# The second cross attention: one stream of 64 steps over all four batches in place of a loop over batches

### Which function is being tuned?

```python
def _L1_xattn_ref(x, latents, mask, g_x, b_x, g_l, b_l, Wq, Wkv, Wout, g_o, b_o):
    scale = 64 ** (-0.5)
    xn = layer_norm(x, g_x, b_x)
    ln = layer_norm(latents, g_l, b_l)
    q = jnp.einsum('bnd,de->bne', ln, Wq)                  # 4 x 256 x 1024
    kv_in = jnp.concatenate([xn, ln], axis=1)              # 4 x 512 x 128
    k, v = jnp.split(jnp.einsum('bnd,de->bne', kv_in, Wkv), 2, axis=-1)
    q, k, v = (split_heads(q), split_heads(k), split_heads(v))
    sim = jnp.einsum('bhid,bhjd->bhij', q * scale, k)      # 256 x 512 per head
    full_mask = jnp.concatenate([mask, jnp.ones((b, m), dtype=bool)], axis=1)
    sim = jnp.where(full_mask[:, None, None, :], sim, max_neg)
    attn = jax.nn.softmax(sim, axis=-1)
    out = jnp.einsum('bhij,bhjd->bhid', attn, v)
    out = jnp.einsum('bne,ed->bnd', out.transpose(0, 2, 1, 3).reshape(b, m, 1024), Wout)
    return layer_norm(out, g_o, b_o)
...
x = x + _L1_xattn_ref(ctx_1024, _layernorm(x, axis=-1), mask_BxS2_bf1, ...)
```

### Which lines change?

The loop over batches is gone. One `PairAttention` runs over 64 steps: the 32 pairs of heads of all batches, and for each pair its two query tiles one after the other. K, q and v of a pair are projected between the parts of the steps, four, three and two steps before the pair's first step (K into bank 6, q and then v into bank 7), and copied by ScalarE (K, q) and VectorE (v) into rings of four pairs. The output projection of a step is one matmul, four steps after the step's scores, accumulated in bank 5 over the 16 steps of a batch. The key masks of all four batches are spread over the partitions ahead of the first step. Scores now have one buffer of two banks (`banks=(0, 1, 2, 4)`), and the scores of step s + 1 are issued at the end of step s, after the masking of step s. The layer norm of a batch's result runs within the steps of the next batch. Blank lines and some lines of context are cut from the diff:

```diff
@@ -280,7 +280,7 @@
...
-                        nc.vector.tensor_tensor_reduce(out=net.probs[:, u % 4, c], in0=self.scores(s, u % 2)[:, c], in1=self.mask[:, c],
+                        nc.vector.tensor_tensor_reduce(out=net.probs[:, u % 4, c], in0=self.scores(s, u % 2)[:, c], in1=self.mask(where)[:, c],
...
@@ -851,52 +851,92 @@
 def layer1_attention(net):
     nc = net.nc
-    (cols_ready, mask_ready, mask_spread, mask_copied, tile_ready,
-     act_emptied, dve_emptied, o_ready, dve_link, act_link, var_ready, seed_ready, *att) = net.signals(22)
-    NORM_IN, NORM_OUT = 4, 6
-    emptied = (act_emptied, dve_emptied)
-    w = net.w1
-    tiles, outs = [], []
-    for m in range(0, 8, 2):
-        tiles.append([(i * S, (i + 1) * S, w["q"][:, (m + i) * P:(m + i + 1) * P], net.kv_in[:, S:2 * S]) for i in range(2)])
-        outs.append(net.qT[:, m:m + 2, :])
-    for m in range(8):
-        tiles.append([(0, BANK, w["kv"][:, m * P:(m + 1) * P], net.kv_in[:])])
-        outs.append(net.kT[:, m, :])
-    for t in range(4):
-        for half in range(2):
-            tiles.append([(0, BANK, net.kv_in[:, t * P:(t + 1) * P], w["kv"][:, 1024 + half * BANK:1024 + (half + 1) * BANK])])
-            outs.append(net.v[:, t, half * BANK:(half + 1) * BANK])
-
-    late_counts, counts = evac_counts(len(tiles) - 4), evac_counts(len(tiles))
-    attn = PairAttention(net, [(hp, [(t, 0, 2 * S)]) for t in range(NT) for hp in range(H16 // 2)], net.kmask_all,
-                         lambda hp, j, qt: net.qT[head_rows(j), hp, qt * P:(qt + 1) * P],
-                         lambda hp, j, a, b: net.kT[head_rows(j), hp, a:b],
-                         lambda hp, j, k: net.v[:, k, (2 * hp + j) * DH:(2 * hp + j + 1) * DH],
-                         lambda hp, j, qt: -DH ** -0.5,
-                         lambda hp, segments: net.qT[:, hp, segments[0][0] * P:(segments[0][0] + 1) * P], att)
-    project = OutProjection(net, attn, net.qT, w["o"], 7, o_ready, lambda p: (p % 8, [p // 8]))
+    (dve_link, act_link, mask_spread, mask_copied, k_ready, k_copied, q_ready, q_copied, v_ready, v_copied, o_ready,
+     z_copied, var_ready, seed_ready, *att) = net.signals(24)
+    w, m = net.w1, net.cross1
+    HP, RING, OUT, K, QV = H16 // 2, 4, 5, 6, 7
+    KT = 2 * NT
+    N = B * HP * NT
+    PER = HP * NT
+    LAST = PER + 3
+    attn = PairAttention(net, [(h, [(t, 0, 2 * S)]) for h in range(B * HP) for t in range(NT)], lambda h: net.kmask_all[:, h // HP, :],
+                         lambda h, j, qt: m["q"][head_rows(j), h % RING, qt * P:(qt + 1) * P],
+                         lambda h, j, a, b: m["k"][head_rows(j), h % RING, a:b],
+                         lambda h, j, k: m["v"][:, h % RING, k, j * DH:(j + 1) * DH],
+                         lambda h, j, qt: -DH ** -0.5,
+                         lambda h, segments: m["out"][:, h % RING, segments[0][0] * P:(segments[0][0] + 1) * P], att, banks=(0, 1, 2, 4))
+    first, steps = -4, N + 5
+    def rows(b):
+        return net.z_padded[:, NT + b * NT:NT + (b + 1) * NT, :]
+    def head(s, ahead):
+        h, t = divmod(s + ahead, NT)
+        return h if t == 0 and 0 <= h < B * HP else None
     with nc.Block() as block:
         @block.tensor
         def _(pe):
-            pe.wait_ge(mask_ready, 1)
-            nc.tensor.matmul(net.ps[:, 7, :], net.ones_b[0:1, :], net.kmask[:], start=True, stop=True).then_inc(mask_spread, 1)
-            pe.wait_ge(cols_ready, 1)
+            for b in range(B):
+                if b >= 1:
+                    pe.wait_ge(mask_copied, b)
+                nc.tensor.matmul(net.ps[:, OUT, :], net.ones_b[0:1, :], net.kmask[:, b, :], start=True, stop=True).then_inc(mask_spread, 1)
             pe.wait_ge(net.w1_loaded, net.w1_count)
-            pe_projections(nc, pe, net, tiles, 6, tile_ready, emptied, 4)
-            for which in range(2):
-                pe.wait_ge(emptied[which], late_counts[which])
-            pe.wait_ge(mask_copied, 1)
-
-            def step_done(step):
-                if step == 0:
-                    for which in range(2):
-                        pe.wait_ge(emptied[which], counts[which])
-                project.step_done(nc, pe, step)
-            attn.pe(nc, pe, at_end(step_done))
-            project.finish(nc, pe)
+            def project_k(h):
+                b, hp = divmod(h, HP)
+                if h >= 1:
+                    pe.wait_ge(k_copied, h)
+                nc.tensor.matmul(net.ps[:, K, :], w["kv"][:, hp * P:(hp + 1) * P], net.kv_all[:, b, :], start=True, stop=True).then_inc(k_ready, 1)
+            def project_q(h):
+                b, hp = divmod(h, HP)
+                if h >= 1:
+                    pe.wait_ge(v_copied, h)
+                nc.tensor.matmul(net.ps[:, QV, 0:S], w["q"][:, hp * P:(hp + 1) * P], net.kv_all[:, b, S:2 * S],
+                                 start=True, stop=True).then_inc(q_ready, 1)
+            def project_v(h):
+                b, hp = divmod(h, HP)
+                pe.wait_ge(q_copied, h + 1)
+                for t in range(KT):
+                    last = nc.tensor.matmul(net.ps[:, QV, t * P:(t + 1) * P], net.kv_all[:, b, t * P:(t + 1) * P],
+                                            w["kv"][:, 1024 + hp * P:1024 + (hp + 1) * P], start=True, stop=True)
+                last.then_inc(v_ready, 1)
+            def project_out(p):
+                h, t = divmod(p, NT)
+                b, hp = divmod(h, HP)
+                pe.wait_ge(attn.out_copied, p + 1)
+                if p % PER == 0:
+                    pe.wait_ge(*((z_copied, b) if b >= 1 else (mask_copied, B)))
+                last = nc.tensor.matmul(net.ps[:, OUT, t * P:(t + 1) * P], m["out"][:, h % RING, t * P:(t + 1) * P], w["o"][:, hp, :],
+                                        start=p % PER == 0, stop=p % PER == PER - 1)
+                if p % PER == PER - 1:
+                    last.then_inc(o_ready, 1)
+            def between(s, part):
+                if part == 0 and 0 <= s - 4 < N:
+                    project_out(s - 4)
+                for ahead, at, piece in ((4, 0, project_k), (3, 0, project_q), (2, 2, project_v)):
+                    h = head(s, ahead)
+                    if part == at and h is not None:
+                        piece(h)
+            def before_scores(s):
+                if s % NT == 0:
+                    pe.wait_ge(k_copied, s // NT + 1)
+                    pe.wait_ge(q_copied, s // NT + 1)
+            def before_values(p):
+                if p % NT == 0:
+                    pe.wait_ge(v_copied, p // NT + 1)
+            attn.pe(nc, pe, between, first, steps, before_scores, before_values)
         @block.gpsimd
         def _(pool):
...
@@ -904,37 +944,57 @@
-            nc.scalar.copy(net.kv_in[:], batch_columns(net, net.kv_all)).then_inc(cols_ready, 1)
-            act.wait_ge(mask_spread, 1)
-            nc.scalar.copy(net.kmask_all[:], net.ps[:, 7, :]).then_inc(mask_copied, 1)
-            empty_projections(nc, act, nc.scalar.copy, net, outs, 6, 0, tile_ready, emptied, 4)
-
-            def step_done(step):
-                if step == NORM_IN:
-                    act_rsqrt_seed(nc, act, link, net, NT, var_ready, 1, seed_ready)
-            attn.act(nc, act, at_end(step_done))
+            for b in range(B):
+                act.wait_ge(mask_spread, b + 1)
+                nc.scalar.copy(net.kmask_all[:, b, :], net.ps[:, OUT, :]).then_inc(mask_copied, 1)
+
+            def copy_k(h):
+                act.wait_ge(k_ready, h + 1)
+                nc.scalar.copy(m["k"][:, h % RING, :], net.ps[:, K, :]).then_inc(k_copied, 1)
+
+            def copy_q(h):
+                act.wait_ge(q_ready, h + 1)
+                nc.scalar.copy(m["q"][:, h % RING, :], net.ps[:, QV, 0:S]).then_inc(q_copied, 1)
+
+            def between(s, part):
+                for ahead, at, piece in ((4, 2, copy_k), (3, 2, copy_q)):
+                    h = head(s, ahead)
+                    if part == at and h is not None:
+                        piece(h)
+                b, rest = divmod(s - LAST - 1, PER)
+                if part == 2 and rest == 0 and 0 <= b < B - 1:
+                    act_rsqrt_seed(nc, act, link, net, NT, var_ready, b + 1, seed_ready)
+            attn.act(nc, act, between, first, steps)
-            nc.vector.tensor_copy(net.kmask[0:1, 0:S], batch_columns(net, net.kmask_f)).then_inc(mask_ready, 1)
-            empty_projections(nc, dve, nc.vector.tensor_copy, net, outs, 6, 1, tile_ready, emptied, 4)
-            dve.wait_ge(mask_copied, 1)
-            last_o = lambda t: net.z_padded[:, bass.ds(net.batch * NT + t, 1), :].rearrange("p t d -> p (t d)")
-            last_rows = last_batch_rows(net, net.z_padded)
-
-            def step_done(step):
-                if step == NORM_IN:
-                    dve_stats(nc, link, net, last_o, NT, 1e-5, var_ready)
-                if step == NORM_OUT:
-                    dve_rsqrt(nc, dve, link, net, NT, seed_ready, 1, net.rstd[:, 0:NT])
```

(53 more changed lines are left out.)

### What does the profiler show before the change?

One profiled execution on the slowest core, in us unless ns is written; L12 is line 12 of the kernel. 1 busy time (PEld: TensorE's weight loads), 2 busy tenths in 40 slices (PEclk: granted clock), 3 DMA queues, 4 the chain that ended last, 5 costly groups with the idle time before them and its releaser, 6 DMA issues. The chain is left out here.

```text
span 1231.5 us, 19811 instructions
## 1 busy us (share of the span) xinstructions
PE 1004.0 (82%) x6392; PEld 695.0 (56%) x6392; DVE 746.7 (61%) x2719; ACT 571.9 (46%) x1512; POOL 312.8 (25%) x454
## 2 busy tenths in 40 slices
PE   4888988567877788579999999897999983785698
PEld 3555664334555556346657657575677752574368
DVE  3836648456677776437457366374666579687641
ACT  1735536145666666327446356364333322272322
POOL 0413314245555552004214133042000020000061
PEclk9999989778999999879999899999899997787699
DMA  7000000300000000230000000000000030000000
GB/s 247 2 0 0 0 0 0 119 1 1 1 1 2 1 1 1 79 142 2 2 0 0 0 0 0 0 0 1 1 1 1 1 154 1 0 1 20 1 1 18
DMA packets 14999, 24.63 MB, mean 20 GB/s; under 512 B 2220, under 2 KB 12503, under 8 KB 14168
## 3 DMA queue, kind: packets, MB, share of 16 engines
q1 hardware_dynamic: 14936, 23.86, 5.4%
HBM read 23.33 MB, written 0.52 MB: 19 GB/s over the span
## 5 line engine op out<-in xcount | busy, mean ns | idle before, releaser
L308 POOL TENSOR_SCALAR arena<-arena,recip 128x256 f32<-128x256 f32 (+3 forms) x384 | 198.6, 530 | 520.0 <-DVE recip L268 519.4
L247 ACT ACTIVATE arena<-arena,negmax 128x256 f32<-128x256 f32 (+3 forms) x384 | 208.1, 543 | 101.3 <-DVE negmax L283 100.6
L194 PE MATMUL ps<-ident,arena 128*128 128x128 f32 x960 | 162.1, 290 | 41.9 <-DVE arena L292 21.6
L194 PEld LDWEIGHTS ps<-ident,arena 128*128 128x128 f32 x960 | 106.3, 144 | 111.1 <-issue 62.0
L182 PE MATMUL ps<-arena 64*128 64x256 f32 (+2 forms) x1024 | 135.0, 385 | 6.8 <-DVE negmax L283 5.8
L207 PE MATMUL ps<-arena 128*64 128x128 f32 (+1 forms) x1536 | 137.5, 315 | 0.0
L207 PEld LDWEIGHTS ps<-arena 128*64 128x64 f32 x1536 | 87.3, 139 | 36.0 <-issue 23.0
L283 DVE CUSTOM_DVE_ANT_0 arena<-ps,kmask_all 128x512 f32<-128x512 f32 x128 | 86.9, 689 | 33.0 <-PE ps L182 31.7
L182 PEld LDWEIGHTS ps<-arena 64*128 64x128 f32 x1024 | 84.2, 187 | 38.9 <-issue 16.6
L120 DVE COPY arena<-ps 128x512 f32<-128x512 f32 x64 | 44.3, 692 | 93.8 <-PE ps L112 93.8
L112 PE MATMUL ps<-kv_in,arena 128*128 128x256 f32 (+1 forms) x256 | 88.4, 517 | 14.0 <-DVE kv_in L399 7.4
(11 more groups left out here) (299 smaller groups left out, 1561.3 us busy)
## 6 DMA issues: line engine op xcount, KB each, us to landing
experts<-in_fc SPq DMA_DIRECT2D x1, 2304.0 KB, 9.3
experts<-in_proj SPq DMA_DIRECT2D x1, 2304.0 KB, 13.7
experts<-in_inter SPq DMA_DIRECT2D x1, 2048.0 KB, 8.9
experts<-in_output SPq DMA_DIRECT2D x1, 2048.0 KB, 13.5
arena<-in_L_ffn_wqkv SPq DMA_DIRECT2D x2, 768.0 KB
rows<-in_rows SPq DMA_DIRECT2D x1, 1090.0 KB, 6.4
arena<-in_L_xattn_Wkv SPq DMA_DIRECT2D x1, 1024.0 KB, 7.5
arena<-in_L_ffn_w SPq DMA_DIRECT2D x2, 341.0 KB
```

The costliest lines, as they stand in the source:

```text
L194: last = nc.tensor.transpose(net.ps[:, self.turn_bank + u % 2, dst:dst + P], net.probs[:, u % 4, src:src + P], net.ident[:])
L247: nc.scalar.activation(x, x, ACT.Exp, bias=net.negmax[:, u % 4, i:i + 1], scale=-1.0, accum_out=net.sums[:, u % 4, i:i + 1]).then_inc(self ...
L308: nc.gpsimd.tensor_scalar(x, x, net.recip[:, u % 4, i:i + 1], 1.0, ALU.mult, ALU.mult).then_inc(self.normed, 1)
```

### How long did it take before?

| | |
|---|---|
| median of 3 runs | 1235.23 us (1223.26 to 1236.9) |
| profiled execution, its own time | 1233.24 us |
| span of its profile | 1231.5 us, 19811 instructions |
| busy share of the span | TensorE 82%, VectorE 61%, ScalarE 46%, GpSimd 25% |
| granted TensorE clock, mean over the span | 0.918 of full speed |
| second cross attention, all four batches | from 531 us to 857 us of the span |
| in those 326 us | TensorE busy 307.20 us, VectorE 181.83, ScalarE 169.49, GpSimd 87.85 |

### What did the forecast say?

TensorE bounds the stretch, busy 76.8 of 81.5 us per batch. 32 pairs at 9.46 us (303), start 6, clock 3, filling and draining 6, bank stalls 6 give 324 against 326; taken as -5: 1230 us, range 1215 to 1245.

### What happened to the run time?

Slower: a run takes 2.4% more time than it did.

The changed kernel takes 1260.68 us (median of 4 runs, 1256.49 to 1262.53), the kernel before 1232.14 us (median of 4, 1223.26 to 1236.9). The ratio is 1.0235, with a 95% interval of 1.0167 to 1.0304: slower by 2.35%. The profiled execution took 1259.88 us, its span is 1258.1 us. A lower clock is not the cause: the mean granted clock was 0.920 to 0.924 in the four runs of the changed kernel and 0.918 in the profile of the kernel before.

What follows compares the result with a forecast made beforehand.

Steps and rivals of the forecast that it cites:

- ramps and seams: Per batch in the kernel before: 8 us of 81.5 are overhead, 32 us over four batches; only ramps, drains and barriers can be saved.
- the bank wait: Next pair's q product waits until VectorE, after two maskings of 0.69 us, copies v out: 0.2 us per pair, 6 in all.
- the sum: Changed stage: pairs, serial start, low clock, filling and draining, and bank stalls together 324 us against 326 before.
- the pair without waits: Steady stream of the changed stage: two steps of 6.52 us plus K, q, v and two output products, 9.46 us.
- The inserted products: Put between the steps of each pair: K 0.86 us, q 0.43, v about 1.05, two output products 0.6 together.
- The slower rival: Five inserted pieces per pair cost TensorE 0.15 us more each, bank wait 0.5: about 30 us, 1255 us; chance of slower 0.11.
- One score buffer costs nothing: Steps of the changed stage: masking ends well before TensorE comes to the next scores, so no cost.
- Start, filling and draining: Both ends of the changed stage: serial start about 6 us, low clock once 3, filling and draining 6.
- the forecast of 318 us without the wait: Changed stage: the forecast sum of 324 us without the 6 us of stalls for the shared bank.
- The four mask products and their copies: Serial start of the changed stage, ahead of the pairs: about 6 us.
- the clock is low once: Changed stage: the TensorE clock is still low one time, costing 3 us.

### Why was the prediction wrong?

The prediction was 1230 us, between 1215 and 1245. It said that the stream saves most of the ramps and seams, which cost about 8 us in each batch, and pays part of that back in a wait for a PSUM bank, so that little changes. The kernel became 2.35% slower, by a measured 28.5 us of the medians.

**The main cause.** The q product of the next pair and the v products of this pair share one PSUM bank. TensorE must wait with q until VectorE has copied v out. In VectorE's order this copy stands behind two maskings, and the second of them waits for transposes that stand behind the v products in TensorE's order. TensorE is idle for 1.28 us in 27 of the 32 pairs; such a pair takes 10.75 us. With the q product alone moved to the bank of K, whose copies ScalarE makes, a pair takes 9.20 us, the changed stage 308.8 us instead of 352.6, and the whole kernel 1213.12 us. The ratio to the kernel before, over the runs made beside it, is 0.981 (0.9724 to 0.9897); by the 1232.14 us measured first it is 0.985. With the bank shared as it was and only the copy of v put ahead of the two maskings, a pair takes 9.59 us and the kernel took 1223.10 us in one run.

**The step that failed: the size of the bank wait.** The prediction saw this wait and gave it 0.2 us in each pair, 6 us in all. It costs 1.55 us in each steady pair (10.75 - 9.20), and 43.8 us over the stage (352.6 - 308.8). That is less than 32 times 1.55, because the first pairs wait less and three pairs of the run without the shared bank have a wait of 0.42 us of another kind, for VectorE's copy of transposed probabilities. The estimate named two maskings of 0.69 us and the copy, and nothing that these wait for. That left out the wait that the second masking has of its own: it writes one of four buffers of probabilities, and may do so only when the transposes of the probabilities four back are done. In the kernel before, transposes came right behind the scores in TensorE's order. The change put four v products of 1.0 us together between them. With six buffers of probabilities, the banks left shared, TensorE's idle time before q fell from 1.28 to 0.25 us and a pair from 10.75 to 9.72. Two thirds of the cost of the bank wait, 1.03 of 1.55 us, are this term. The other 0.52 us is still more than the 0.2 put down. Even with v copied first, 0.39 us (9.59 - 9.20) stay: the q product then starts 0.51 us after the output product instead of 0.22, right when the copy of v ends, and the next product 0.63 us after q instead of 0.53. Why that last step takes 0.1 us more is not shown.

**Luck in the number.** The kernel with six buffers took 1230.86 us in one run, the very number of the prediction, and its stage 322.4 us where the sum had 324. This is two errors that cancel: the pair without waits is 0.26 us shorter than forecast, and the bank costs 0.32 us more than forecast even there.

**The inserted products cost what was said.** The prediction put K, q, v and two output products at 2.94 us in a pair. In the run with q in the bank of K, the K product takes 0.95 us, q 0.53, v 1.00 and the two output products 0.45, from start to start, 2.93 together; put down were 0.86, 0.43, 1.05 and 0.6. The pair without waits was put at 9.46 us and measures 9.20; the difference lies in the products of the two steps, 6.27 us instead of 6.52. Part of it is that transposes give way to an output product after 0.44 us (643.81 to 644.25), and to the product with the values after 0.59 before (563.48 to 564.07). The slower rival, in which each inserted product costs 0.15 us more for semaphore waits and weight loads, did not happen: TensorE is busy for 50.00 of 50 us in the middle of that run, at a clock of 1.00. That rival had the time nearly right, 1255 us, but by another sum: it gave the bank wait 0.5 us.

**One score buffer costs nothing, as was said.** The kernel before with that part of the change alone took 0.995 times its time (0.9899 to 1.0), with the same step of 3.26 to 3.27 us. The trace after has 130.6 us in which VectorE waits for scores, which looks like an objection. But VectorE is idle for want of work there: with q moved, it still waits for them for 84.6 us in 57 waits, and the stage is shorter than before.

**Start, filling and draining came out about as forecast.** Of the 308.8 us of the stage without the bank wait, 32 pairs at 9.20 us are 294.4; the other 14.4 stand against 15 in the prediction. So the forecast of 318 us without the wait was 9 us too high, nearly all of it by the length of a pair. The four mask products and their copies took 4.4 us (529.86 to 534.21) where 6 were put down, and the clock is low once: 0.57 granted in the first 12.7 us. Against the 324.8 us of before, the stage without the bank wait is 16 us shorter. So the change holds a real gain of some 16 us, and the bank wait takes 44.

**The signs that were there.** The wait on the transposes is in the code of the maskings, as `dve.wait_ge(self.turned, u - 3)`. An estimate from the durations above, counted from the end of the scores: four v products 1.0 us, transposes 0.6, the second masking 0.6, the copy of v 0.7, which is 2.9, while TensorE comes to the q product after v 1.0, transposes 0.4 and the output product 0.2, which is 1.6. The wait is then about 1.3 us, and the trace has 1.28. The transposes do not pass the v products that stand before them: they start at 607.48, the v products at 606.49. The Trainium skill, on the page "TensorE: Matmul & The Clock Gate", section "Step-by-step: what each phase is for", says that only weight loads are pulled ahead and matmuls stay in program order, and this trace agrees. The Trainium skill's page "PSUM — Partial Sum Buffer", section "Summary: rules for kernel authors", advises that TensorE write a different bank while another engine reads one. The runs agree: in the changed kernel q goes into the bank that VectorE reads, and so has to wait; in the bank of K it does not meet VectorE's copy, and the stage gives back 43.8 us.

### What carries over to other kernels?

When work is inserted into a pipelined order, list for each engine what every one of its waits now stands behind on the other engine, not only the durations: a buffer ring that was long enough can become the longest wait because one foreign product moved between a producer and its consumer. Of two products that must share a PSUM bank, look for those whose copies are not held up behind other waits; here that choice alone was worth 44 us of a 353 us stage. When the engine that bounds a steady stream is idle for 12% of the time in the middle of it, look for what it waits for at each gap. The longest wait in the list can be one that costs nothing, as the 130.6 us of VectorE were here.

### What did the runs show of the hardware?

The granted clock of the same program differs between executions and between passes of the same loop. In the kernel before, the pass from 612.5 to 694 us ran at a mean granted clock of 0.96 with TensorE busy for 76.78 us. In the run of that kernel with one score buffer, whose projections are the same instructions, two of the four passes kept 1.00 (columns as in the windows above):

```profile
526.00:607.00 81.00, 76.64 (x593) 52.77 (x593) 45.77 (x135) 42.39 (x110) 21.95 (x32) 0.96 0.06 20
607.00:688.00 81.00, 73.97 (x593) 50.95 (x593) 46.02 (x136) 42.63 (x111) 21.94 (x32) 1.00 0.00 0
```

TensorE's busy time for the same 593 records falls by 2.7 us from the first of these passes to the second. Each pass but the first begins after a gap of 2.5 to 2.8 us in which TensorE does nothing. Whether the clock stays at its high level (2.4 GHz) over the gap was not the same in every pass, though the gap was: after a gap of 2.75 us the kernel before had a granted clock of 0.85 in the 21 us from 613, and the run with one score buffer, also after 2.75 us, kept 1.00 in the pass from 607 to 688. This is the first matmul of that pass:

```profile
608.75 0.38 PE L885 MATMUL ps<-kmask,ones_b 1*128 1x512 bf16 x1 [2.75 <-DVE kmask L920]
```

This may be part of why the kernel before scatters by about 1.5% (1229.5 to 1248.72 us in 13 runs beside these experiments). The mean granted clock over those executions goes with the time, from 0.917 in the shortest to 0.900 in the longest, but no run isolates the gaps.
